# Dense graph polynomial with a top-4 selection per row: rounding on ScalarE, vectors on another queue, and a new order of the steps beside the products

**Profiler page.** How to read it: one execution, slowest core, us unless ns; L and a number is a source line. 1 busy time by engine, 2 the same in 40 slices (tenths; PEclk the granted TensorE clock), 3 DMA queues, 4 the chain that set the end, 5 groups by cost and what they waited for, 6 DMA issues and landing times. The chain is left out here.

```text
span 271.4 us, 3287 instructions
## 1 busy us (share of the span) xinstructions
PE 238.5 (88%) x1170; PEld 199.0 (73%) x1170; DVE 193.6 (71%) x311; ACT 90.6 (33%) x189; POOL 70.2 (26%) x73
## 2 busy tenths in 40 slices
PE   7779999998999999991799999999999999999200
PEld 7667888776797897891688988988888888767200
DVE  0788878979839274367956357997997997998541
ACT  1678735774234035003414602702702702100000
POOL 2130000092022100000000005166066066266552
PEclk9999999999999999997599999999999999999855
DMA  5947539870999866689490364020000000000010
GB/s 175 422 177 226 170 93 253 155 208 7 312 283 279 247 23 30 263 275 290 164 251 5 26 181 110 10 74 19 5 15 19 5 16 19 5 22 19 19 53 11
DMA packets 14826, 33.49 MB, mean 123 GB/s; under 512 B 4829, under 2 KB 9244, under 8 KB 14814
## 3 DMA queue, kind: packets, MB, share of 16 engines
q1 hardware_dynamic: 13022, 31.59, 42.9%
q0 software_dynamic: 1648, 1.74, 2.7%
q10 hardware_dynamic: 144, 0.00, 0.0%
HBM read 32.61 MB, written 0.71 MB: 123 GB/s over the span
## 5 line engine op out<-in xcount | busy, mean ns | idle before, releaser
L945 PE MATMUL U<-A_hi,L_lo 128*128 128x512 f32 (+3 forms) x321 | 120.8, 376 | 8.2 <-DVE L_hi L722 7.3
L947 PE MATMUL U<-A_hi,L_hi 128*128 128x512 f32 (+3 forms) x321 | 118.8, 370 | 0.0
L946 PE MATMUL U<-A_lo,L_hi 128*128 128x512 f32 (+3 forms) x321 | 118.8, 370 | 0.0
L945 PEld LDWEIGHTS U<-A_hi,L_lo 128*128 128x128 f32 (+1 forms) x321 | 59.9, 186 | 19.9 <-DVE L_hi L722 7.6
L947 PEld LDWEIGHTS U<-A_hi,L_hi 128*128 128x128 f32 (+1 forms) x321 | 59.6, 186 | 10.7
L946 PEld LDWEIGHTS U<-A_lo,L_hi 128*128 128x128 f32 (+1 forms) x321 | 59.8, 186 | 10.2
L760 DVE CUSTOM_DVE_ANT_0 V<-prod,vec_bc 128x1354 f32<-128x1354 f32 (+1 forms) x22 | 35.7, 1623 | 26.5 <-DMA prod<-in_adj_dram 17.0
L405 POOL DMA_INDIRECT gathered<-g_scratch,index x24 | 29.7, 1239 | 92.3 <-DVE index L848 81.6
L451 ACT ACTIVATE LT<-LT,s 128x128 f32<-128x128 f32 x80 | 24.3, 389 | 34.3 <-DVE LT L666 34.3
L510 ACT ACTIVATE L_hi<-LT 128x1536 fp32r<-128x1536 f32 x8 | 11.9, 1487 | 64.0 <-DVE LT L709 55.3
L405 POOL DMA_INDIRECT h<-g_scratch,index x20 | 22.6, 1131 | 32.5 <-DVE index L848 28.0
(11 more groups left out here) (133 smaller groups left out, 180.4 us busy)
## 6 DMA issues: line engine op xcount, KB each, us to landing
prod<-in_adj_dram SPq DMA_DIRECT2D x28, 677.0 KB, 6.6
row_stage<-in_adj_dram SPq DMA_DIRECT2D x32, 160.0 KB, 5.7
vec_bc<-vec_scratch SPq DMA_DIRECT2D x3, 677.0 KB, 6.1
row_stage<-in_adj_dram SPq DMA_DIRECT2D x2, 677.0 KB, 6.4
prod<-in_adj_dram SPq DMA_DIRECT2D x4, 338.5 KB
gathered<-g_scratch,index POOLq DMA_INDIRECT x24, 2.4
y_out<-in_x_dram SPq DMA_DIRECT2D x1, 320.0 KB
g_scratch<-h POOLq DMA_DIRECT2D x1, 320.0 KB, 4.5
```

Source lines behind the costliest of these rows:

```text
L945: mm.matmul(o, lo, A_hi[:, k, c0:c1], start=(k == 0), stop=False)
L946: mm.matmul(o, hi, A_lo[:, k, c0:c1], start=False, stop=False)
L947: return mm.matmul(o, hi, A_hi[:, k, c0:c1], start=False, stop=False)
```

**Starting point.**

| | before |
|---|---|
| time, median of three runs | 273.54 us |
| the profiled execution | 273.11 us, its span 271.4 us |
| TensorE matmuls (PE) | 238.5 us, 88% of the span |
| TensorE weight loads (PEld) | 199.0 us, 73% |
| VectorE (DVE) | 193.6 us, 71% |
| ScalarE (ACT) | 90.6 us, 33% |
| GpSimd (POOL) | 70.2 us, 26% |
| moved by DMA | 33.49 MB, 123 GB/s on average |

**Reference program.**

```python
def _laplacian(A):
    d = jnp.sum(A, axis=-1)
    dinv = 1.0 / jnp.sqrt(d)
    return A * dinv[:, None] * dinv[None, :]

def _poly(A, theta):
    t = jax.nn.sigmoid(theta)
    P = jnp.eye(N)
    seg = P
    for i in range(2):
        seg = seg @ A
        P = P + seg * t[i]
    return P

h = jnp.maximum(_layernorm(x, axis=-1), 0.0)
S = _laplacian(_poly(_laplacian(adj), theta))
rank = jnp.argsort(jnp.argsort(-S, axis=-1), axis=-1)
S = S * jnp.where(rank < 4, 1.0, 0.0)        # the 4 largest of each row
out = x + (S @ h) @ W.T + b
# x: (1354, 64), adj: (1354, 1354), theta: (2,), W: (64, 64), all float32
```

**Modification.**

- The row sums on ScalarE write the rounded A, and VectorE casts nothing; VectorE takes only the low part. `SUMMED` says which row sums are taken at which step of the head. The low part of tile 1 moves from GpSimd to VectorE.
- The theta exponential comes after the first row sum; its function is called once on zeros at the start.
- The first four blocks of L(0) and L(1) are transposed at once, and fewer idle matmuls stand before them.
- The vectors are stored and broadcast from ScalarE's queue. ScalarE itself waits for the vector, and later for the stores.
- The second streaming of A has V as a further slot, and `times_vector` writes its products over its source. Three tiles for the first pass are asked for before the staged rows of L(2) and L(3).
- The scaling of L(2) moves behind the head; the first two tiles of the first vector pass come before its diagonal.
- In the first pass L(3) takes its diagonal after tile 5 (tile 4 before) and its low part after tile 7 (tile 5 before). L(5) moves from inside the second pass to behind it, L(6) from behind the third vector into the ranking, and the steps of ranking and L(7) to L(10) interleave anew. ScalarE issues the store and broadcast of the second vector before it copies product 2 and rounds L(4).
- The transposed last columns of each L are scaled by a step of their own, so that the diagonal waits only for the main part.

The core of the diff:

```diff
--- before.py
+++ after.py
@@ -55,7 +55,7 @@
...
-    PIECES = [range(0, 1), range(1, 4)] + BLK[1:]
+    SUMMED = {1: (), 2: (3,), 3: (4,), 4: (5, 6), 5: (7, 8), 6: (9, 10), 7: (11,)}
...
@@ -189,17 +188,16 @@
...
-            return min(k, MIX) + (k == 0)
+            return min(k, MIX) + 1
...
-        slots = stream + [prod[:, i, :] for i in range(2)]
-        slot_of = [n % len(slots) if n < MV1 else (n - MV1) % RING for n in range(len(streamed))]
-
-        slot_of[MV2 + 6:] = [(2, 0)[n % 2] for n in range(NT - 6)]
+        slots = stream + [prod[:, i, :] for i in range(2)] + [V[:, :]]
+        slot_of = [n % (RING + 2) if n < MV1 else (0, 1, 2, 0, 1)[n - MV1] if n < MV1 + RING + 2 else
+                   (RING + 2, 2, 0, 1)[(n - MV1 - RING - 2) % (RING + 1)] for n in range(len(streamed))]
...
@@ -266,6 +264,8 @@
...
                     sp.wait_ge(mv_done, old - MV1 + 1)
+                elif n >= MV1:
+                    sp.wait_ge(Llo_ready, NC)
...
@@ -294,41 +281,31 @@
...
                 load_stream(n)
-            sp.wait_ge(lo_ready, 1)
-            sp.wait_ge(tile1_low, 1)
+            for n in range(MV1, MV1 + RING):
+                load_stream(n)
             sp.wait_ge(T_made, T_count(1))
             load_stage(2, stage_in[0])
-            load_stream(MV1)
             load_stage(3, stage_in[1])
-            store_vector(0)
-            load_stream(MV1 + 1)
-            broadcast_vector(0)
-            for n in range(MV1 + 2, MV2 + 1):
+            for n in range(MV1 + RING, len(streamed)):
                 load_stream(n)
                 if n == MV1 + 5:
                     sp.wait_ge(T_made, T_count(2))
                     load_stage(4, stage_in[0])
-                if n == MV1 + 8:
+                if n == MV2 + 2:
                     sp.wait_ge(T_made, T_count(3))
                     load_stage(5, stage_in[1])
-            store_vector(1)
-            load_stream(MV2 + 1)
-            broadcast_vector(1)
-            for n in range(MV2 + 2, len(streamed)):
-                load_stream(n)
-                if n == MV2 + 6:
+                if n == MV2 + 7:
                     sp.wait_ge(T_made, T_count(4))
                     load_stage(6, stage_in[0])
...
-            store_vector(2)
-            broadcast_vector(2)
...
@@ -416,10 +389,8 @@
...
+            act.wait_ge(cleared, 1)
+            nc.scalar.activation(zv[:, :], zv[:, :], ACT.Exp)
...
@@ -428,19 +399,20 @@
...
+                high = A_hi[:, k, :] if k <= MIX else A_lo[0:lanes(k), MIX, :]
+                if k == MIX:
+                    act.wait_ge(masks_ready, 4)
+                nc.scalar.activation(high, src, ACT.Copy, scale=sign_of_A[:, :] if k == MIX else 1.0,
                                      accum_out=deg[0:lanes(k), k:k + 1]).then_inc(deg_ready, 1)
...
@@ -451,43 +423,56 @@
...
+            def store_vector(v):
+
+                act.wait_ge(vec_ready, v + 1)
+                act.dma_start(vec_dram[0:MAIN].rearrange("(p k) -> p k", k=FULL),
+                              vec_cols[:, 0:FULL]).then_inc(vec_stored, 16)
+                act.dma_start(vec_dram[MAIN:NT * P].rearrange("(p k) -> p k", k=1),
+                              vec_cols[:, FULL:NT]).then_inc(vec_stored, 16)
+
+            def broadcast_vector(v):
+
+                act.wait_ge(vec_stored, 32 * (v + 1))
+                act.dma_start(vec_bc[:, :], vec_dram[0:N].partition_broadcast(P)).then_inc(vec_in, 16)
+
             row_sum(0)
+            act.wait_ge(theta_in, 16)
+            nc.scalar.activation(t[:, :], th[:, :], ACT.Exp, scale=-1.0).then_inc(th_exp, 1)
             act.wait_ge(T_made, 1)
             act.wait_ge(s_ready, 1)
-            head_scale(0, 0, 1, 1)
+            head_scale(0, 0, 1)
+            act.wait_ge(T_made, 2)
+            head_scale(0, 1, 2)
             act.wait_ge(hd_diag, 1)
-            head_high(0, 0, 1)
-            act.wait_ge(T_made, 2)
-            head_scale(0, 1, 2, 2)
-            head_high(0, 1, 2)
+            head_high(0, 0, 1, 1)
+            head_high(0, 1, 2, 2)
             row_sum(1)
-            for k in range(1, NB):
-                if k == 1 or k % 4 == 0:
-                    act.wait_ge(T_made, k // 4 + 3)
-                for i in {1: (), 2: (3,), 3: (4, 5), 4: (6, 7)}.get(k, (k + 3,)):
-                    if i < NB:
-                        row_sum(i)
-                if k >= MIX:
-
-                    act.wait_ge(LT_turned, 1)
-                    half = range(MIX // 2) if k == MIX else range(MIX // 2, MIX)
-                    scale_main(LT2, half).then_inc(LT2_scaled, 1)
+            act.wait_ge(s_ready, 2)
+            head_scale(1, 0, 2)
+            act.wait_ge(hd_diag, 2)
+            head_high(1, 0, 2, 3)
+            row_sum(2)
+            for k in range(2, NB):
+                if k >= 4 and k % 4 == 0:
+                    act.wait_ge(T_made, k // 4 + 2)
+                for i in SUMMED.get(k, ()):
+                    row_sum(i)
...
-                if k < HEAD:
-                    act.wait_ge(hd_diag, k + 1)
+                head_scale(k, 0, 2)
+                head_high(k, 0, 2, k + 2)
                 if k % 4 == 3:
 
                     act.sem_inc(T_used, 1)
-                head_high(k, 0, 2)
-                if k == 1:
-                    row_sum(2)
-                if k == NT - 3:
-                    act.wait_ge(deg_ready, NB)
+                if k == 7:
+                    act.wait_ge(sign_mended, 1)
                     nc.scalar.activation(D[:, :], deg[:, 0:NT], ACT.Sqrt).then_inc(rs_sqrt, 1)
+                if k == 8:
+                    store_vector(0)
+                if k == 9:
+                    broadcast_vector(0)
...
@@ -497,15 +482,19 @@
...
-            def scale_tile(m, p):
+            def scale_turned(m):
 
                 act.wait_ge(LT_turned, m - 1)
-                scale_main(LT)
+                scale_main(LT).then_inc(main_scaled, 1)
+
+            def scale_transposed(m, p):
+
                 act.wait_ge(T_made, T_count(m))
                 scale_mixed(p).then_inc(LT_scaled, 1)
 
             def high_tile(m, p):
                 act.wait_ge(LT_ready, m - 1)
+                act.wait_ge(LT_scaled, m - 1)
                 act.wait_ge(U_done, m - 1)
...
@@ -514,6 +503,10 @@
...
+            act.wait_ge(ln_sqrt_in, 1)
+            nc.scalar.activation(rstd[:, :], mean[:, :], ACT.Sqrt).then_inc(ln_sqrt, 1)
+            act.wait_ge(LT_turned, 1)
+            scale_main(LT2).then_inc(LT2_scaled, 1)
...
@@ -526,39 +519,43 @@
...
-            act.wait_ge(ln_sqrt_in, 1)
-            nc.scalar.activation(rstd[:, :], mean[:, :], ACT.Sqrt).then_inc(ln_sqrt, 1)
 
             copy_product(1, 1, 1)
-            scale_tile(3, 1)
+            scale_turned(3)
             act.wait_ge(hT_made, 1)
             nc.scalar.activation(hT, hT_ps, ACT.Copy).then_inc(hT_copied, 1)
             nc.scalar.activation(WT_sb[:, :], WT_ps, ACT.Copy).then_inc(hT_copied, 1)
+            scale_transposed(3, 1)
             high_tile(3, 1)
             act.wait_ge(g_made, 1)
             nc.scalar.activation(h[:, :, :], g_ps, ACT.Copy).then_inc(g_copied, 1)
-            scale_tile(4, 0)
+            scale_turned(4)
+            store_vector(1)
+            broadcast_vector(1)
+            copy_product(2, 0, 2)
+            scale_transposed(4, 0)
             high_tile(4, 0)
-            copy_product(2, 0, 2)
-            scale_tile(5, 1)
-
-            high_tile(5, 1)
+            scale_turned(5)
             act.wait_ge(slot_freed, 1)
             copy_product(3, 1, 3)
-            scale_tile(6, 0)
+            scale_transposed(5, 1)
             act.wait_ge(rs_in, 1)
             nc.scalar.activation(w[:, :], deg2[:, :], ACT.Sqrt).then_inc(rs_sqrt, 1)
+            store_vector(2)
+            high_tile(5, 1)
+            broadcast_vector(2)
+            scale_turned(6)
+            copy_product(4, 0, 4)
+            scale_transposed(6, 0)
             high_tile(6, 0)
-            copy_product(4, 0, 4)
...
@@ -604,21 +601,12 @@
...
+            def low(k):
                 if k < HEAD:
                     dve.wait_ge(stage_in[k], stage_count(k))
                 else:
                     wait_streamed(dve, k - HEAD)
-                if k < MIX:
-                    v.tensor_copy(A_hi[:, k, :], source(k)).then_inc(hi_ready, 1)
-                elif k == MIX:
-                    dve.wait_ge(masks_ready, 4)
-                    v.tensor_scalar(A_hi[:, k, :], source(k), sign_of_A[:, :], None, ALU.mult).then_inc(hi_ready, 1)
-                else:
-                    v.tensor_copy(A_lo[0:lanes(k), MIX, :], source(k)).then_inc(hi_ready, 1)
...
-                dve.wait_ge(hi_ready, k + 1)
+                dve.wait_ge(deg_ready, k + 1)
...
@@ -672,44 +664,51 @@
...
-                if k + 1 < NB:
-                    high(k + 1)
-                    scale_of(k + 1)
-                head_low(k, 0, 2, k + 2)
-                if k + 1 < NB:
-                    low(k + 1)
```

(215 more changed lines are left out.)

3 lines of the change are left out of this document (removed).

**Forecast.** TensorE was taken to bound the kernel from first block to last product, losing some 10.4 us at the gap before L(5) and its slow clock. Shrinking that gap gave 273.5 - 2.8 = 270.7 us, range 263 to 277.

**Effect.** Run time went up by 3.2%.

The changed kernel takes 282.27 us (281.66 to 282.87) beside 273.54 us before: a ratio of 1.032 (95% interval 1.028 to 1.035), 8.7 us slower. The profiled execution has a span of 279.4 us, where the one before had 271.4.

The account below looks back on a forecast made before the run.

Parts of the forecast that it names:

- the gap before L(5) with its slow clock: Before the product with L(5): 7.3 us of TensorE waiting plus slow clock, some 10.4 us; the gap shrinks by 2.5 to 3.
- the 3.1 us put on the clock: Around the product with L(5): granted clock 0.81, then 0.68 of full, costing about 3.1 us.
- publishes the second vector near 87: End of the first vector pass: second vector published at 87 instead of 98.3, as VectorE loses its casts in the head.
- where 10 were put: Start of the first vector pass: some 10 us earlier, because VectorE loses its casts in the head and runs ahead.
- L(4)'s rounding behind the wait for the stored vector: On ScalarE before the second pass: the pass begins about 16 us after publication instead of 14.8, at 103.
- eleven tiles take 1.72 us each: Second vector pass, now ahead of L(5): eleven tiles at 1.72 us each, ending at 122.
- 127.5 to 128: Behind the second pass: about 6 us of further steps after 122, so L(5) is ready at 127.5 to 128.
- the head gains nothing and loses nothing: Head: no gain, since the exponential after the first row sum offsets the idle time removed there.
- L(6) can come after two ranks: Behind the second pass: no cost entered for L(6)'s new place; late L(6) appeared only in the slower case.
- both ends follow TensorE's last product: End of both kernels: the end follows TensorE's last product, so the 2.8 us gain carries through, 273.5 to 270.7.
- The way to a slower kernel that was named: Head wait for first broadcast idles TensorE, late vectors delay L(5), L(6) about 4 us: about 278; slower by over 0.5%: 0.24.

**Why the prediction was wrong.**

The main cause of the 8.7 us is the new order of VectorE's steps around the second vector pass: L(5) is completed behind the whole pass, and L(6) behind the return of the third vector and two ranks. The second cause is that ScalarE waits for the stores of the vectors ahead of work that the products need. With L(5) put back inside the pass, and L(6) and the ranks in their old places with it, the ratio to the kernel before fell from 1.032 to 0.984; with the two broadcasts alone moved behind the roundings on ScalarE it fell to 1.002; with both to 0.955. And the new order put alone into the kernel before cost 6.6%, with 24.9 us of wait for L(5) instead of 7.3. What is left of the change beside these two makes the kernel 4.5% faster.

The direction was wrong: a gain of 2.8 us was forecast, 270.7, and the change lost 8.7. TensorE's delay against the kernel before can be followed from product to product: it reaches L(5) 4.5 us later (127.7 against 123.1), begins L(5) 8.0 us later (138.5 against 130.4), L(6) 10.5 us later (163.8 against 153.2), L(7) 12.2 us later (185.4 against 173.2), and after that it loses only 0.1 us more. The steps in turn:

- That TensorE is the bound and that the gap before L(5) with its slow clock can be won or lost: right. In the kernel before the product with L(5) took 22.8 us and the others behind it 20.0; the 2.8 us between them are near the 3.1 us put on the clock. In the changed kernel's stretch of 130 to 140 us the granted clock was 0.51 of full, and TensorE was idle for most of it (1.53 us busy). But most of the delay did not arise there: 4.5 us of it came from ahead of L(5), 3.5 from the longer wait for L(5), and 4.2 from there to L(7), the wait for L(6) among them.
- That VectorE runs ahead and publishes the second vector near 87: right, 88.7 (98.3 before), with a first pass that began 8.0 us earlier (56.0 against 64.0) where 10 were put.
- That L(4)'s rounding behind the wait for the stored vector costs the pass a little, start at 103: mis-sized. The pass began at 107.4. ScalarE stood idle for 12.85 us, until it had issued the broadcast of the second vector at 98.9, and the rounding, low part and transpose followed one after another. With both broadcasts moved, the pass began 14.7 us after its vector was published instead of 18.7.
- That eleven tiles take 1.72 us each and the pass ends at 122: the largest miss on the way to L(5). From first to last tile it took 24.0 us (107.4 to 131.4) instead of 18.9, with 6.1 us of waits for tiles. Four slots helped, but not enough for a pass with nothing else in it.
- So L(5) was ready at 138.4 and not at 127.5 to 128: 4.4 us from the start of the pass, 5 from the tiles, and 1 from what follows it.
- That the head gains nothing and loses nothing: wrong. It gained at first: the third block of the sum began at 19.3 instead of 21.1 us. Then TensorE stood 7.6 us, and the granted clock was 0.73 in the stretch of 48 to 56 us and 0.85 in that of 56 to 64. The sum had no term for ScalarE's wait for the stored first vector, and so none for the two blocks of the head behind it in ScalarE's order, nor for the transpose of L(2) behind those in VectorE's.
- That L(6) can come after two ranks: the sum gave it no price. TensorE waited 2.7 us for it, and 5.5 us where L(5) came sooner.
- That both ends follow TensorE's last product: wrong for the kernel before, where the tail began 4.1 us behind TensorE. This took 4 of TensorE's 12.3 us off the loss.

The way to a slower kernel that was named, in which the first broadcast leaves TensorE idle before its third product and late vectors push L(5) and L(6) back by about 4 us, 278 us, had the right places, and too small a size: 8.0 us for L(5) and 10.5 for L(6). In the runs with the waits moved its first part showed itself: 4.7 and 3.2 us of wait before the product with L(2). In the changed kernel what held the head was ScalarE's wait for the store.

What can't be told apart by these runs is how much of the 4.8 points is L(5) and how much L(6) and the ranks, as all were put back together. The waits of 10.8 us for L(5) and 2.7 for L(6) are no measure of it, for the second hides behind the first. In the changed kernel L(6) is complete at 163.6 us, and TensorE was not what held it: the two ranks ahead of it began at 148.6, when the third vector was back, and took 11.1 us. So an estimate from these rows is that L(5) alone put back would have let TensorE begin L(6) no sooner than 163.6, hardly before the 163.8 measured, and L(6) alone put back would have saved at most its 2.7 us. By this estimate it takes both; neither was tried alone.

On the queue itself: the stores of the vectors were no faster from ScalarE than from SyncE (below). The Trainium skill, "DMA: Bandwidth & Descriptors", section "Issuing engines are not separate DMA queues", says that transfers started by different engines run on the same 16 DMA engines and that another issuer saves only the time to issue. The trace agrees: with both broadcasts moved, the second vector needed 14.7 us from its publication to the first tile of the pass, and 14.8 in the kernel before.

**What to carry to other kernels.**

Work that another engine needs soon can stand inside a pass that waits for its tiles, and costs little there: here 4.7 us of steps made the pass 1.6 us longer and brought their result 16 us earlier. Where two waits follow each other on one engine, the second can hide behind the first: here the wait for L(6) grew from 2.7 to 5.5 us when that for L(5) shrank. Before a queue is moved to a compute engine, list what stands behind its waits on that engine, and then what stands behind that on the next one; a wait of 7.5 us for a store went through two engines and stopped the third. A pass should be priced with its waits for tiles, not with the time of its instructions.

**What the runs showed of the hardware.**

A vector is stored in two transfers, first 5.0 KB (40 bytes from each of 128 partitions), then 0.5 KB (4 bytes from each), and the small one is the slow one. DMA issues of the kernel before and then of the changed one: KB each, median us from issue to landing.

```profile
vec_bc<-vec_scratch SPq DMA_DIRECT2D x3, 677.0 KB, 6.1
...
vec_scratch<-vec_cols SPq DMA_DIRECT2D x3, 5.0 KB, 1.5
vec_scratch<-vec_cols SPq DMA_DIRECT2D x3, 0.5 KB, 7.8
```

```profile
vec_bc<-vec_scratch ACTq DMA_DIRECT2D x3, 677.0 KB, 4.7
...
vec_scratch<-vec_cols ACTq DMA_DIRECT2D x3, 5.0 KB, 3.3
vec_scratch<-vec_cols ACTq DMA_DIRECT2D x3, 0.5 KB, 8.5
```

So most of each wait for a stored vector is for 512 bytes, 4 from each partition. Whether the size of the pieces, the place behind the other store or something else makes it slow was not tried. And the broadcast to 128 partitions, which writes 677 KB and follows, lands in 6.1 and 4.7 us, less than the 0.5 KB take.
